# Flag loads, closing matmuls and the router product of a graph layer with experts

## The edit

On both engines that use them, the flags of a step are loaded at the head of the step. On TensorE they were loaded behind the second layer, and on VectorE behind the low parts of the messages. The three closing matmuls write two columns of their bank instead of 512. The router product becomes a function and is called twice: for the first three tiles of nodes inside expert 0's first product, behind the transposes of the last two tiles, and for these two behind that product. Its result moves from bank p_b to bank p_a, GpSimd waits for one tile of nodes at a time, and VectorE waits for both calls.

```diff
--- before.py
+++ after.py
@@ -782,14 +782,14 @@
                     def step(i, b, first=False, last=False):
                         g = 4 * i + b
                         rows, nt = (LAST, 1) if last and b == 3 else (TE, T)
+                        if not (last and b == 3):
+                            dve.load(flags, active[:, bass.ds((g + 1) * NT, NT)])
                         for j in range(KF):
                             dve.wait_ge(msg_hi, KF * g + j + 1)
                             nc.vector.tensor_tensor(msg[0:rows, 1, 0:nt, j * P:(j + 1) * P], p_msg[j][0:rows, 0:nt],
                                                     msg[0:rows, 0, 0:nt, j * P:(j + 1) * P],
                                                     ALU.subtract).then_inc(msg_lo, 1)
                         if not (last and b == 3):
-
-                            dve.load(flags, active[:, bass.ds((g + 1) * NT, NT)])
                             for j in range(KF):
                                 message(j, g + 1, (b + 1) % 4, LAST if last and b == 2 else G)
                             if last and b == 2:
@@ -826,6 +826,7 @@
 
                     def step(i, b, first=False, last=False):
                         g = 4 * i + b
+                        pe.load(flags, active[:, bass.ds(g * NT, NT)])
                         for j in range(KF):
                             pe.wait_ge(msgT_ok, KF * g + j + 1)
 
@@ -835,7 +836,6 @@
                             done.then_inc(msg_psum, 1)
                         if not (last and b == 3):
                             second_layer(g + 1, (b + 1) % 2, LAST if last and b == 2 else G)
-                        pe.load(flags, active[:, bass.ds(g * NT, NT)])
                         for n in range(NT):
                             with pe.If_ne(flags[n], 0):
 
@@ -854,7 +854,8 @@
                     pe.wait_ge(active_in, 16)
                     groups(pe, step)
                     for bank in p_agg:
-                        last = nc.tensor.matmul(bank[:], zeros_r[:, 0:TP], zeros_r[:], start=False, stop=True)
+                        last = nc.tensor.matmul(bank[:, 0, 0:2], zeros_r[:, 0:TP], zeros_r[:, 0:2],
+                                                start=False, stop=True)
                     last.then_inc(summed, 1)
 
         msg_mem.close()
@@ -894,7 +895,7 @@
                      for bank in (p_h[0], p_h[1], p_h[2], p_b, p_y01[0])]
             p_b1T = p_y01[1][:, 0:NE * KH]
             b2_bank = (p_a, p_b, p_h[0])
-            p_log = p_b[0:TP, 0:NT * NE].rearrange("p (t e) -> p t e", t=NT)
+            p_log = p_a[0:TP, 0:NT * NE].rearrange("p (t e) -> p t e", t=NT)
             (ids2_ok, chain2, aggT_psum, bn_done, var_ok, std3_ok, scale_ok, shift_ok, yT_ok, back_psum, joined, eps_ok, std4_ok, x1_ok, ln_done, xn_ok, xnT_psum, xnT_hi, xnT_lo, log_psum, log_ok, exp_ok, weight_ok, wT_psum, wT_ok,
              b1_psum, b1T_ok, b2_psum, b2_ok, pad_ok, h_psum, hid_ok, h_split, y_psum, y_added, out_in,
              bias_ok, xnT_ok) = sems(
@@ -943,8 +944,8 @@
                 def _(pool):
                     nc.gpsimd.iota(expert_id[:], pattern=[[0, NT], [1, NE]], base=0, channel_multiplier=0,
                                    allow_small_or_imprecise_dtypes=True).then_inc(ids2_ok, 1)
-                    pool.wait_ge(xnT_lo, NT)
                     for t in range(NT):
+                        pool.wait_ge(xnT_lo, t + 1)
                         cols = slice(t * TP, (t + 1) * TP)
                         nc.gpsimd.tensor_tensor(xnT[:, :, cols], xnT_hl[0][:, :, cols], xnT_hl[1][:, :, cols],
                                                 ALU.add).then_inc(xnT_ok, 1)
@@ -1152,7 +1153,7 @@
                     early, late = range(2), range(2, NT)
                     hidden_lo(0, 0, start=True)
 
-                    dve.wait_ge(log_psum, 1)
+                    dve.wait_ge(log_psum, 2)
                     dve.wait_ge(ids2_ok, 1)
                     dve.wait_ge(n_in, 16 * 5)
                     then(nc.vector.tensor_tensor(logit, p_log, over_nodes(gate_b[:, 0, :]), ALU.add))
@@ -1246,6 +1247,7 @@
                         for n, m, lo, up in parts(range(KH), first):
                             if first and n == KH:
                                 transpose_nodes(ND, NT)
+                                router_product(0, ND)
                                 pe.wait_ge(xnT_lo, NT)
                                 pe.wait_ge(pad_ok, 3)
                             if not (first and n < 4):
@@ -1276,14 +1278,17 @@
                                     q += 1
                             last.then_inc(y_psum, 1)
 
+                    def router_product(lo, up):
+                        for t in range(lo, up):
+                            pe.wait_ge(xnT_ok, t + 1)
+                            for k in range(KF):
+                                last = nc.tensor.matmul(p_log[:, t, :], xnT[:, k, t * TP:(t + 1) * TP],
+                                                        wg_sb[:, k, :], start=k == 0, stop=k == KF - 1)
+                        last.then_inc(log_psum, 1)
+
                     pe.wait_ge(xnT_lo, ND)
                     first_product(0, 0, first=True)
-                    pe.wait_ge(xnT_ok, NT)
-                    for t in range(NT):
-                        for k in range(KF):
-                            last = nc.tensor.matmul(p_log[:, t, :], xnT[:, k, t * TP:(t + 1) * TP], wg_sb[:, k, :],
-                                                    start=k == 0, stop=k == KF - 1)
-                    last.then_inc(log_psum, 1)
+                    router_product(ND, NT)
                     first_product(0, 1)
                     second_product(0, 0, first=True)
                     pe.wait_ge(weight_ok, 1)
```

## The program it belongs to

```python
x = x + _L0_gnn_ref(_layernorm(x), edge_index, edge_attr, ...)
x = x + _L0_ffn_ref(_layernorm(x)[None], ...)[0]

def _L0_gnn_ref(x, edge_index, edge_attr, ...):
    h = jnp.concatenate([x[dst], x[src], edge_attr], axis=1)
    gate = jax.nn.sigmoid(_bn(jax.nn.silu(h @ W1f + b1f) @ W2f + b2f, g_int, beta_int))
    msg = gate * (jax.nn.silu(h @ W1m + b1m) @ W2m + b2m)
    agg = jax.ops.segment_sum(msg, dst, num_segments=N)
    return jax.nn.relu(x + _bn(agg, g_bn, beta_bn))

def _L0_ffn_ref(x, Wg, bg, bias, W1, b1, W2, b2):
    gate_logits = x_flat @ Wg + bg + bias
    topk_vals, topk_idx = jax.lax.top_k(gate_logits, 2)
    topk_w = jax.nn.softmax(topk_vals, axis=-1)
    combine = (jax.nn.one_hot(topk_idx, 8) * topk_w[..., None]).sum(axis=1)
    h = jax.nn.relu(jnp.einsum('td,edh->teh', x_flat, W1) + b1)
    y = jnp.einsum('teh,ehd->ted', h, W2) + b2
    out = jnp.einsum('ted,te->td', y, combine)
```

## Where the time went without the edit

| | |
|---|---|
| median of 3 runs | 830.07 us (829.22 to 830.83) |
| span of the profiled execution | 829.7 us |
| TensorE busy | 786.0 us, 95% |
| VectorE busy | 516.8 us, 62% |
| ScalarE busy | 453.4 us, 55% |
| GpSimd busy | 450.2 us, 54% |
| granted TensorE clock, 600 to 640 us (message pass) | 1.00 |
| the same, 683 to 701 us (normalizations) | 0.50 |
| the same, 701 to 716 us (expert 0, router) | 0.84 |
| the same, 716 to 731 us (expert 1) | 0.89 |
| the same, 731 to 745 us (expert 2) | 1.00 |

### One profiled run, no edit

How to read it: one execution, slowest core, us unless ns; L and a number is a source line. 1 busy time by engine, 2 the same in 40 slices (tenths; PEclk the granted TensorE clock), 3 DMA queues, 4 the chain that set the end, 5 groups by cost and what they waited for, 6 DMA issues and landing times. The chain is left out here.

```text
span 829.7 us, 14468 instructions
## 1 busy us (share of the span) xinstructions
PE 786.0 (95%) x4537; PEld 679.9 (82%) x4538; DVE 516.8 (62%) x887; ACT 453.4 (55%) x800; POOL 450.2 (54%) x381
## 2 busy tenths in 40 slices
PE   4879999999999999999999999999999985999998
PEld 3658888888888888888888878888888874899998
DVE  3346666566665566566656457778788866655563
ACT  2425555545454555444555467776766674747570
POOL 1377777777777777777777135555445460200000
PEclk9889999999999999999999989999999995999999
DMA  6689999999999999999999866666655532012101
GB/s 178 201 252 334 350 327 338 316 339 345 335 326 342 332 326 326 329 345 335 332 333 332 321 228 224 234 219 221 218 202 204 203 128 101 1 28 101 51 25 32
DMA packets 66430, 201.47 MB, mean 243 GB/s; under 512 B 9826, under 2 KB 17554, under 8 KB 66402
## 3 DMA queue, kind: packets, MB, share of 16 engines
q1 hardware_dynamic: 40266, 118.12, 40.2%
q0 software_dynamic: 25024, 81.94, 29.7%
q10 hardware_dynamic: 1112, 1.06, 0.5%
HBM read 155.93 MB, written 45.14 MB: 242 GB/s over the span
## 5 line engine op out<-in xcount | busy, mean ns | idle before, releaser
L119 POOL DMA_INDIRECT pre<-table_dst,idx x157 | 173.9, 1107 | 49.4 <-issue 47.5
L436 POOL DMA_INDIRECT from_src<-table_src,idx x157 | 156.8, 999 | 51.8 <-issue 46.9
L355 POOL TENSOR_TENSOR hvT_lo<-hv,hvT_hi 128x1024 fp32r<-128x1024 f32 x40 | 99.3, 2484 | 115.0 <-ACT hvT_hi L350 115.0
L567 PE MATMUL p_h<-eaT_hi,w_hi 128*128 128x512 f32 (+1 forms) x320 | 137.2, 429 | 1.7 <-DVE eaT_lo L492 1.7
L516 DVE TENSOR_TENSOR pre<-pre,from_src 128x512 f32<-128x512 f32 (+1 forms) x157 | 99.2, 693 | 46.8 <-DMA from_src<-table_src,idx 46.6
L567 PE MATMUL p_h<-eaT_lo,w_hi 128*128 128x512 f32 (+1 forms) x320 | 126.8, 396 | 0.0
L567 PE MATMUL p_h<-eaT_hi,w_lo 128*128 128x512 f32 (+1 forms) x320 | 126.4, 395 | 0.0
L530 DVE TENSOR_TENSOR h_lo<-h_full,h_hi 128x512 fp32r<-128x512 f32 (+1 forms) x80 | 54.4, 680 | 100.2 <-ACT h_full L471 100.0
L576 PEld LDWEIGHTS p_h<-ident,pre 128*128 128x128 f32 x628 | 79.7, 142 | 27.8 <-DVE pre L516 7.0
L576 PE MATMUL p_h<-ident,pre 128*128 128x128 f32 x628 | 96.0, 276 | 5.9 <-DVE pre L516 5.8
L470 ACT ACTIVATE h_hi<-p_h 128x512 fp32r<-128x512 f32 (+1 forms) x80 | 47.1, 588 | 96.1 <-PE p_h L576 96.1
(11 more groups left out here) (217 smaller groups left out, 1698.2 us busy)
## 6 DMA issues: line engine op xcount, KB each, us to landing
h_val<-hv_st SPq DMA_DIRECT2D x40, 512.0 KB, 4.6
z_gate<-zg_st SPq DMA_DIRECT2D x40, 512.0 KB, 7.8
hv<-h_val SPq DMA_DIRECT2D x40, 512.0 KB, 4.4
gate<-z_gate SPq DMA_DIRECT2D x40, 512.0 KB, 3.3
ea<-in_edge_attr_dram SPq DMA_DIRECT2D x39, 512.0 KB, 7.2
raw<-in_L_ffn_W_dram SPq DMA_DIRECT2D x16, 512.0 KB, 4.6
pre<-table_dst,idx POOLq DMA_INDIRECT x157, 6.4
from_src<-table_src,idx POOLq DMA_INDIRECT x157, 6.7
```

Of the source, the lines that this page charges most:

```text
L119: pool.indirect_dma_start(pre[b][0:n, t, :], None, table_dst, bass.IndirectOffsetOnAxis(ap=idx[b][0:n, t:t + 1], axis=0)).then_inc(got_dst ...
L355: nc.gpsimd.tensor_tensor(hvT_hl[b % 2][1][:], hv[b][:], hvT_hl[b % 2][0][:], ALU.subtract).then_inc(hv_lo, 1)
L436: pool.indirect_dma_start(from_src[b][0:n, t, :], None, table_src, bass.IndirectOffsetOnAxis(ap=idx[b][0:n, T + t:T + t + 1], axis=0)).the ...
L567: nc.tensor.matmul(p_h1[c][:, 0:w], w1_hl[wp][:, k, c * P:(c + 1) * P], eaT_hl[b % 2][dp][:, k, 0:w], start=n == 0, stop=False)
```

## Measured

Run time went up by 1.4%.

The changed kernel takes 842.9 us (841.97 to 843.68) against 830.45 us of the kernel before: ratio 1.014, 95% interval 1.0114 to 1.0166. It is slower by some 12 us. The profiled execution has a span of 840.3 us, 10.6 us more than that of before.

What follows compares the result with a forecast made beforehand. TensorE was taken as the limit through the message pass; last step 1.0, closing matmuls 1.1, router 2.2 and clock 0.4 summed to 4.7 us off 830.1, or 825.4 us, range 823.0 to 827.8.

Steps and rivals of the forecast that it cites:

- frees nothing by itself: Steady message step: TensorE's transposes follow the scatter matmuls without idle, so moving its flag load to the head gains nothing there.
- way to a slower kernel: Message steps: load between scatter matmuls and transposes opens a hole, 0.2 us in each of 40 steps, 833.4 us; slower 0.06.
- The last step: End of the message pass: flag load ahead of the wait for the messages takes back about 1.0 us.
- The closing matmuls: Three matmuls before the sums are copied out: two columns instead of 512, 1.64 to about 0.5 us, 1.1 us less.
- The router: Between expert 0's first half and expert 1: six of ten products move into an earlier hole, net gain some 2.2 us.
- The clock: Expert 1's first product, 8.57 us against 6.98 later: closing the hole brings back part of 1.6 us, counted as 0.4.

## Afterwards

### Why the prediction was wrong

The prediction was 825.4 us, a gain of 4.7; the kernel took 842.9 us against 830.45, a loss of 12.45 us.

**The main cause** is TensorE's flag load at the head of the message step, and what it adds to a closed loop of waits. Moved there alone, in the kernel before, it made 840.5 us of 830.1. TensorE goes through its stream in order: the wait for the low parts of the messages, the scatter matmuls of the active block, the branches past the blocks that are left, and now the load, and only then the next transposes. In the trace of that kernel the load takes 1.23 us (0.59 in the first of each four steps), and the branches start about 0.27 us apart. From the transposes ScalarE and VectorE need 2.6 us to the next low parts. Transposes, low parts, branches, load and transposes thus form a closed loop. With four branches left it takes 2.60 + 2.66 = 5.26 us in most steps, more than the 4.6 us of matmul work in a step, and the loop sets the pace; each branch fewer takes about 0.3 us off (2.66 to 2.35 with three left). Before, the load stood ahead of the wait and ran while ScalarE and VectorE made the low parts. With TensorE's load left there and VectorE's alone moved to the head, the low parts came late in some steps, and the leg from them to the transposes came down to 1.28 us; so TensorE's load adds about 1.4 us to the loop (2.66 - 1.28). Turning the order of the blocks on TensorE, load still at the head, cut the extra cost of the first seventeen groups from 9.5 to 0.1 us and moved the loss to the last nine, which then cost 4.9 us more than before: 3.4 in the legs from the low parts to the transposes, and 1.5 in one step, where VectorE made the low parts late.

**The step that failed** is the one that called the moved load neutral in a steady step, "frees nothing by itself", because the transposes followed the scatter matmuls with no idle. No idle in front of an instruction says that its stream was early enough, not by how much. The trace of before held the figure that was passed over: the last step lost 1.16 us to the load and four branches, and those were about to go where at most 0.95 us of scatter matmuls cover them. It also lists the load itself, at 1.24 us. The prediction named this hole as its way to a slower kernel, at 0.2 us a step, 8 us and a chance of 0.06. With both loads moved it was 0.42 us a step on the average (16.6 us over 39), up to 1.5 in a step; with TensorE's alone it was 0.30 (11.5 us over 39).

**VectorE's load** was not priced in the prediction. Alone at the head it made the low parts late, 3.5 us after the transposes in the first of each four steps where 2.55 is usual, and the kernel still took 831.8 against 830.1 us: TensorE had the slack. With TensorE's load at the head, too, the slack is gone and the lateness counts. In the steps the two moves cost 11.5 and 1.0 us apart and 16.6 together.

**The last step** came as forecast: 1.0 us, since the last scatter matmuls started 0.13 us after their data and not 1.16. **The closing matmuls** saved 0.85 us and not 1.1: three of them with two columns still take 0.79 us.

**The router** in two parts gave 2.5 us (8.52 to 6.02 between expert 0's first half and expert 1) where 2.2 were forecast. **The clock** was put at 0.4 us; between the two traces it gave 2.3. In expert 0's first half the granted clock was 0.59 before and is 0.70 now, in expert 1's first product 0.80 before and 1.00 now, in the windows of these stretches:

```profile
700.68:706.60 5.92, 5.92 (x26) 5.91 (x27) 2.90 (x11) 1.97 (x5) 0.00 (x0) 0.59 0.00 0
...
715.10:723.70 8.60, 8.60 (x51) 8.60 (x51) 5.80 (x22) 6.19 (x15) 0.00 (x0) 0.80 0.00 0
```
```profile
716.06:721.10 5.04, 5.04 (x25) 5.04 (x26) 3.68 (x11) 1.97 (x5) 1.45 (x2) 0.70 0.00 0
...
727.20:734.20 7.00, 7.00 (x50) 7.00 (x51) 5.52 (x21) 6.97 (x18) 0.00 (x0) 1.00 0.00 0
```

The columns are window, length, busy time (and instructions) of TensorE, its weight loads, VectorE, ScalarE and GpSimd, then granted clock, DMA share and GB/s. The first fence is the kernel before, the second the changed one. Ahead of expert 1 TensorE had idled about 1 us and then done ten narrow products, and ran part of expert 1 at 1.2 GHz; with the idle gone it ran all of it at 2.4. The two stretches gave 0.8 us (5.91 to 5.10) and 1.5 us (8.57 to 7.04).

The 0.8 us are luck. Six traces have the router in one piece: that of the kernel before and those of five variants in which only flag loads or the order of the blocks differ. In them expert 0's first half took 5.07 to 6.44 us, so 5.10 is nothing new. The 1.5 us are more likely the router's. Expert 1's first product took 8.36 to 8.57 us in five of the six, and 7.03 and 7.04 in the two traces with the router in two parts. But in the sixth it took 7.04 us as well, with the idle time and the narrow products in place; there expert 0's first half had been slowest. The lines of that trace (start us, us, what):

```profile
706.01 6.44 PE p_h L1256 x24
...
720.93 7.04 PE p_h L1256 x48
```

So that the removed idle keeps the clock up in expert 1 is not shown. From the start of expert 0 to the end of expert 1's first product the six traces take 22.0 to 23.3 us and the other two 18.1 and 18.2, some 4 to 5 us less.

With both loads put back, closing matmuls and router alone took 826.9 us against 830.1 (ratio 0.9939 to 0.9983). So there was a real gain, 1.4 to 5.1 us by the runs, and the loads ate it and 12 us more.

### What to carry to other kernels

"Earlier in program order" is not "earlier in time": ask what the engine's stream waits for ahead of the new place, and whether what the moved instruction now delays leads back to that wait. A register load belongs where the stream has run far ahead of its engine, as behind the twelve large matmuls here (before, it ran from 553.59 to 554.84 us in one step, and these matmuls until 557.0), and not between a wait and the instructions that feed the engines which will answer that wait. Where only the last step of a loop loses time, it may be enough to change the last step alone; that was not tried here.

### What the runs showed of the hardware

- TensorE stood still behind a register load whose value nothing needed yet. With the load behind the transposes, TensorE was idle 0.5 to 0.6 us ahead of the second layer's matmuls, 12.2 us in 26 holes, and the kernel took 850.3 us against 831.3. In one such step the load ran from 631.60 to 632.83 us, and the matmuls behind it started at 632.98. The Trainium skill, page "Advanced Engine Details and Errata", section "Sequencer Loop", says of a control instruction that "Other engine instructions can be read & queued while ucode executes". By that rule, if it covers such a load, there would be no holes; for this load the trace shows them, and the measurement decides.
- The load of five flags into registers took 1.23 us of TensorE's stream and 1.19 of VectorE's (medians), but 0.58 to 0.62 us for every fourth group from group 4 on, in every trace. Why is open. What a second load in a row costs is open, too: a kernel with two in a row shows one a step in its trace (839.3 us in one execution, against 840.5 with one).
- A branch that is only passed takes about 0.27 us of TensorE's stream (four started from 560.4 to 561.2 us), and the leg from the low parts to the transposes, load included, was 2.66 us with four left and 2.35 with three. With two or fewer it was 2.08, where the matmuls set the pace again.
